# Three of the 25 expert tiles cut to 240 rows, with a plan that deals out halves

### Which function is being tuned?

```python
h = cat(tokens_of_images, txt)                  # 32 x 165 rows of 192
h = h + attention(layernorm(h))
x = layernorm(h)
x = x + self_attention(layernorm(x))            # of the block that is added to h
x = x + gelu(x @ mlp_w1 + mlp_b1) @ mlp_w2 + mlp_b2
xm = layernorm(x)                               # 5280 rows
logits = xm @ gate_w.T + gate_b                 # 4 experts, the best 2 of each row
gates = softmax(top_k(logits, 2))
for e in range(4):
    he = gelu(xm @ exp_w1[e] + exp_b1[e])       # 192 -> 768
    x = x + comb[:, e] * (he @ exp_w2[e] + exp_b2[e])
return h + x
```

### What was edited?

Tiles 22, 23 and 24 have 240 rows (2 parts) and the other 22 keep 480. Lists are taken as pairs of half tiles plus, where a list's rest is at most 240 rows, a single half. The late plan deals with eight lists instead of four: the pairs of the four experts first, then their singles; pairs beyond the 13 late full tiles are split into two of the last three tiles. All counts that engines wait for follow the new number of parts. In the diff below, the widths `n` are put in the same way in the operations that are left out (the scaling of rows on ScalarE, their low part on VectorE, the waits of the output), and `tri` and `expert_no` grow from 4 to 8 lists.

```diff
@@ -49,7 +49,11 @@
 
 EARLY_GROUPS = GROUPS - 5
 EARLY = -(-(EARLY_GROUPS * GT * TOPK - NE * (GT - 1)) // GT)
-TILES = (ROWS * TOPK) // GT + NE - 1
+FULL = (ROWS * TOPK) // GT
+HALVES = NE - 1
+TILES = FULL + HALVES
+LATE = FULL - EARLY
+LISTS = 2 * NE
 REGION = ROWS
 LIST_ROWS = NE * REGION + GT
 BLOCKS = LIST_ROWS // GT
...
+def parts_of(i):
+    return TG if i < FULL else TG // 2
+
+
+def rows_of(i):
+    return TB * parts_of(i)
+
+
+def parts_to(i):
+    return TG * min(i, FULL) + (TG // 2) * max(i - FULL, 0)
+
+
+def adds_to(i):
+    return sum(parts_of(j) for j in range(i % 2, i + 1, 2))
...
         def load_tile(i, at):
             start = sp.value_load(plan[0:1, 1, i:i + 1], min_val=0, max_val=LIST_ROWS - GT)
-            sp.dma_start(RT[:, at, :, :], listd[bass.ds(start, GT), :].rearrange("(a p) c -> p a c", p=TB)).then_inc(rows_in[at], 16)
+            sp.dma_start(RT[:, at, 0:parts_of(i), :],
+                         listd[bass.ds(start, rows_of(i)), :].rearrange("(a p) c -> p a c", p=TB)).then_inc(rows_in[at], 16)
 
...
             if i >= 4:
-                sp.wait_ge(y_ready, (i - 3) * TG)
+                sp.wait_ge(y_ready, parts_to(i - 3))
             load_b2(i)
...
         def add_tile(i):
-            for t in range(TG):
-                pool.wait_ge(y_ready, i * TG + t + 1)
+            for t in range(parts_of(i)):
+                pool.wait_ge(y_ready, parts_to(i) + t + 1)
                 if i == 0 and t == 0:
                     for b in range(XBUF):
                         pool.wait_ge(base_stored[b], 16 * ((GROUPS + XBUF - 1 - b) // XBUF))
                 if i > 0 and t == 0:
-                    pool.wait_ge(added[(i - 1) % 2], 16 * TG * ((i - 1) // 2 + 1))
+                    pool.wait_ge(added[(i - 1) % 2], 16 * adds_to(i - 1))
                 nc.gpsimd.indirect_dma_start(
...
-        def gelu(base, m, bias):
+        def gelu(base, m, bias, n=GT):
             act.wait_ge(up_ps, base + m + 1)
             act.wait_ge(hid_ready, base + m + 1)
-            nc.scalar.activation(GF[:, m % 3, :], PS[:, 2 + m % 2, 0:GT], ACT.Gelu, bias=bias, scale=1.0).then_inc(gelu_ready, 1)
+            nc.scalar.activation(GF[:, m % 3, 0:n], PS[:, 2 + m % 2, 0:n], ACT.Gelu, bias=bias, scale=1.0).then_inc(gelu_ready, 1)
...
 
         def row_hidden(i, at, ms):
-            base = (GROUPS + i) * KH
+            base, n = (GROUPS + i) * KH, rows_of(i)
             for m in ms:
                 dve.wait_ge(gelu_ready, base + m + 1 + 2)
-                steps.link(cp(GH[at][:, m, :], GF[:, m % 3, :]))
-                tt(GL[at][:, m, :], GF[:, m % 3, :], GH[at][:, m, :].bitcast(F32), ALU.subtract).then_inc(hid_ready, 1)
+                steps.link(cp(GH[at][:, m, 0:n], GF[:, m % 3, 0:n]))
+                tt(GL[at][:, m, 0:n], GF[:, m % 3, 0:n], GH[at][:, m, 0:n].bitcast(F32), ALU.subtract).then_inc(hid_ready, 1)
 
...
 
         def row_meta(i, at, q):
             dve.wait_ge(rows_in[at], 16 * q + 16)
-            steps.link(tt(cs4[:, :, :], RT[:, at, :, D:D + NE], one_hot[:, i, :].unsqueeze(1).to_broadcast([TB, TG, NE]), ALU.mult))
-            nc.vector.tensor_reduce(cs[:, i, :], cs4[:, :, :], AX_X, ALU.add)
-            cp(ids[:, i, :], RT[:, at, :, D + NE].bitcast(I32)).then_inc(meta_ready, 1)
-
-        def running_sum(counts):
-            steps.link(tt(ahead_m[:, :, :], tri[0:TB, :, :], counts[:, :].unsqueeze(1).to_broadcast([TB, NE, NE]), ALU.mult))
-            steps.link(nc.vector.tensor_reduce(ahead[:, :], ahead_m[:, :, :], AX_X, ALU.add))
-
-        def tiles_of_lists(comparison, from_tile):
-
-            steps.link(tt(jump[:, :], carry[:, :], region[:, :], ALU.subtract))
-            steps.link(tt(ntile_gt[:, :, :], jump[:, :].unsqueeze(2).to_broadcast([TB, NE, GROUPS]),
+            n = parts_of(i)
+            steps.link(tt(cs4[:, 0:n, :], RT[:, at, 0:n, D:D + NE], one_hot[:, i, :].unsqueeze(1).to_broadcast([TB, n, NE]), ALU.mult))
+            nc.vector.tensor_reduce(cs[:, i, 0:n], cs4[:, 0:n, :], AX_X, ALU.add)
+            cp(ids[:, i, 0:n], RT[:, at, 0:n, D + NE].bitcast(I32)).then_inc(meta_ready, 1)
+
+        def running_sum(counts, n):
+            m = lists_at[:, 0:n * n].rearrange("p (a b) -> p a b", a=n)
+            steps.link(tt(m, tri[0:TB, 0:n, 0:n], counts[:, :].unsqueeze(1).to_broadcast([TB, n, n]), ALU.mult))
+            steps.link(nc.vector.tensor_reduce(ahead[:, 0:n], m, AX_X, ALU.add))
+
+        def length_of_lists():
+            steps.link(tt(jump[:, 0:NE], carry[:, :], region[:, :], ALU.subtract))
+
+        def tiles_of_lists(to, comparison, from_tile):
+
+            steps.link(tt(ntile_gt[:, :, :], jump[:, 0:NE].unsqueeze(2).to_broadcast([TB, NE, GROUPS]),
                           tile_rows[:, from_tile:from_tile + GROUPS].unsqueeze(1).to_broadcast([TB, NE, GROUPS]), comparison))
-
-        def assign(lo, n):
-
-
-            steps.link(stt(jump[:, :], ntile[:, :], float(GT), region[:, :], ALU.mult, ALU.add))
-            steps.link(tt(passed[:, 0:n, :], tile_i[:, 0:n].unsqueeze(2).to_broadcast([TB, n, NE - 1]),
-                          ahead[:, 1:NE].unsqueeze(1).to_broadcast([TB, n, NE - 1]), ALU.is_ge))
-            steps.link(nc.vector.tensor_reduce(tile_expert[:, 0:n], passed[:, 0:n, :], AX_X, ALU.add))
-            cp(plan[:, 0, lo:lo + n], tile_expert[:, 0:n])
-            steps.link(tt(one_hot[:, lo:lo + n, :], tile_expert[:, 0:n].unsqueeze(2).to_broadcast([TB, n, NE]),
-                          expert_no[:, :].unsqueeze(1).to_broadcast([TB, n, NE]), ALU.is_equal))
-            steps.link(tt(chosen[:, 0:n, :], one_hot[:, lo:lo + n, :], jump[:, :].unsqueeze(1).to_broadcast([TB, n, NE]), ALU.mult))
-            steps.link(nc.vector.tensor_reduce(tile_start[:, 0:n], chosen[:, 0:n, :], AX_X, ALU.add))
+            steps.link(nc.vector.tensor_reduce(to[:, :], ntile_gt[:, :, :], AX_X, ALU.add))
+
+        def assign(lo, n, lists, to):
+
+            passed = lists_at[:, 0:n * (lists - 1)].rearrange("p (a b) -> p a b", a=n)
+            chosen = lists_at[:, 0:n * lists].rearrange("p (a b) -> p a b", a=n)
+            steps.link(tt(passed, tile_i[:, 0:n].unsqueeze(2).to_broadcast([TB, n, lists - 1]),
+                          ahead[:, 1:lists].unsqueeze(1).to_broadcast([TB, n, lists - 1]), ALU.is_ge))
+            steps.link(nc.vector.tensor_reduce(tile_expert[:, 0:n], passed, AX_X, ALU.add))
+            steps.link(tt(to, tile_expert[:, 0:n].unsqueeze(2).to_broadcast([TB, n, lists]),
+                          expert_no[:, 0:lists].unsqueeze(1).to_broadcast([TB, n, lists]), ALU.is_equal))
+            steps.link(tt(chosen, to, jump[:, 0:lists].unsqueeze(1).to_broadcast([TB, n, lists]), ALU.mult))
+            steps.link(nc.vector.tensor_reduce(tile_start[:, 0:n], chosen, AX_X, ALU.add))
             steps.link(tt(tile_start[:, 0:n], tile_start[:, 0:n], tile_rows[:, 0:n], ALU.add))
-            ts(plan[:, 1, lo:lo + n], tile_start[:, 0:n], float(LIST_ROWS - GT), None, ALU.min).then_inc(plan_ready, 1)
+            steps.link(ts(plan[:, 1, lo:lo + n], tile_start[:, 0:n], float(LIST_ROWS - GT), None, ALU.min))
 
         def plan_early():
 
-            tiles_of_lists(ALU.is_ge, 1)
-            steps.link(nc.vector.tensor_reduce(full[:, :], ntile_gt[:, :, :], AX_X, ALU.add))
-            running_sum(full)
-            steps.link(ts(ntile[:, :], ahead[:, :], -1.0, None, ALU.mult))
-            steps.link(ts(taken[:, :], ntile[:, :], float(EARLY), 0.0, ALU.add, ALU.max))
-            tt(taken[:, :], taken[:, :], full[:, :], ALU.min)
-            assign(0, EARLY)
+            length_of_lists()
+            tiles_of_lists(full, ALU.is_ge, 1)
+            running_sum(full, NE)
+            steps.link(ts(taken[:, :], ahead[:, 0:NE], -1.0, None, ALU.mult))
+            steps.link(ts(taken[:, :], taken[:, :], float(EARLY), 0.0, ALU.add, ALU.max))
+            steps.link(tt(taken[:, :], taken[:, :], full[:, :], ALU.min))
+            steps.link(stt(jump[:, 0:NE], ahead[:, 0:NE], -float(GT), region[:, :], ALU.mult, ALU.add))
+            assign(0, EARLY, NE, one_hot[:, 0:EARLY, :])
+            cp(plan[:, 0, 0:EARLY], tile_expert[:, 0:EARLY]).then_inc(plan_ready, 1)
 
         def plan_late():
 
-            tiles_of_lists(ALU.is_gt, 0)
-            steps.link(nc.vector.tensor_reduce(ntile[:, :], ntile_gt[:, :, :], AX_X, ALU.add))
-            steps.link(tt(full[:, :], ntile[:, :], taken[:, :], ALU.subtract))
-            running_sum(full)
-            steps.link(tt(ntile[:, :], taken[:, :], ahead[:, :], ALU.subtract))
-            assign(EARLY, TILES - EARLY)
+            length_of_lists()
+            tiles_of_lists(ntile, ALU.is_gt, 0)
+            steps.link(ts(jump[:, 0:NE], jump[:, 0:NE], float(GT // 2), None, ALU.subtract))
+            tiles_of_lists(full, ALU.is_gt, 0)
+            tt(left[:, 0:NE], full[:, :], taken[:, :], ALU.subtract)
+            steps.link(tt(left[:, NE:LISTS], ntile[:, :], full[:, :], ALU.subtract))
+            running_sum(left, LISTS)
```

(100 more changed lines are left out.)

### What did one profiled run look like?

How to read it: one execution, slowest core, us unless ns; L and a number is a source line. 1 busy time by engine, 2 the same in 40 slices (tenths; PEclk the granted TensorE clock), 3 DMA queues, 4 the chain that set the end, 5 groups by cost and what they waited for, 6 DMA issues and landing times.

```text
span 1334.5 us, 28572 instructions
## 1 busy us (share of the span) xinstructions
PE 1223.0 (92%) x9963; PEld 1043.9 (78%) x9963; DVE 979.7 (73%) x2685; ACT 709.0 (53%) x1636; POOL 413.6 (31%) x395
## 2 busy tenths in 40 slices
PE   7899989999999989999996899999988999999995
PEld 6677777777777777777775799998877998998995
DVE  5567777777867777777865678777786888788784
ACT  1355645555455645555456754455434655655652
POOL 2101110111101110111110137877575445345444
PEclk9999999999999999999999999999989999999998
DMA  2571022101221022101400524437556667666642
GB/s 102 139 189 56 10 62 62 54 25 44 62 60 55 8 62 62 54 27 42 100 16 3 200 53 86 86 72 191 162 121 161 161 186 165 167 180 163 175 110 31
DMA packets 96971, 125.64 MB, mean 94 GB/s; under 512 B 9526, under 2 KB 89175, under 8 KB 92927
## 3 DMA queue, kind: packets, MB, share of 16 engines
q1 hardware_dynamic: 72463, 103.05, 25.7%
q0 software_dynamic: 24432, 21.62, 10.9%
HBM read 71.25 MB, written 53.38 MB: 93 GB/s over the span
## 4 chain that ended last, share of the span: by engine, by line
PE 53%; DVE 19%; issue 14%; POOL 7%; ACT 4%; DMA 1%; another core or an unknown queue 0%; POOLq 0%; DVEq 0%; ACTq 0%; SPq 0%
PE PS L1532 44%; PE PS L1535 8%; POOL expert_rows L700 3%; POOL rs L634 2%; DVE st L1052 2%; DVE nb L1128 2%; DVE K L1140 1%; DVE XA L1063 1%; DVE mv L1055 1%; DVE Z L1063 1%; DVE H L1095 1%; ACT Q L830 1%; ACT XAT L754 1%; POOL out L688 1%; DVE ZS L1110 1%
## 5 line engine op out<-in xcount | busy, mean ns | idle before, releaser
L1532 PE MATMUL PS<-w2r,GH 128*120 (+1 forms) x864 | 257.6, 362 | 2.0 <-DVE GL L1302 1.5
L634 POOL TENSOR_TENSOR rs<-ve,minus_half 128x3 f32<-128x3 f32 (+1 forms) x80 | 58.8, 735 | 598.8 <-DVE ve L1057 598.8
L738 POOL DMA_INDIRECT out<-YO,ids x100 | 164.4, 1644 | 180.4 <-DVE flag L1485 161.2
L1532 PE MATMUL PS<-w2r,GL 128*120 (+1 forms) x864 | 217.1, 251 | 0.0
L779 ACT ACTIVATE PX<-PS,nb 128x165 f32<-128x165 f32 x576 | 175.2, 421 | 76.5 <-DVE nb L1128 72.8
L944 ACT ACTIVATE GF<-PS,b1c 128x480 f32<-128x480 f32 x216 | 142.3, 660 | 138.2 <-PE PS L1532 120.2
L1532 PE MATMUL PS<-XH,w1r 128*128 128x480 f32 x432 | 172.6, 400 | 15.7 <-ACT GF L944 8.4
L1532 PEld LDWEIGHTS PS<-w2r,GH 128*120 128x120 f32 x864 | 157.0, 182 | 5.0 <-DVE GL L1302 4.2
L1532 PEld LDWEIGHTS PS<-w2r,GL 128*120 128x120 f32 x864 | 159.2, 184 | 0.0
L1535 PE MATMUL PS<-ident,PX 128*128 128x128 f32 x864 | 134.5, 283 | 18.7 <-DVE PT L1133 12.0
L1128 DVE TENSOR_REDUCE nb<-PS 128x6 f32<-128x990 f32 x96 | 112.1, 1182 | 48.2 <-PE PS L1532 48.2
(11 more groups left out here) (252 smaller groups left out, 2375.1 us busy)
## 6 DMA issues: line engine op xcount, KB each, us to landing
w1r<-expert_w_parts SPq DMA_DIRECT2D x25, 1536.0 KB
expert_rows<-empty SPq DMA_DIRECT2D x45, 369.4 KB, 5.6
RT<-expert_rows SPq DMA_DIRECT2D x25, 369.4 KB
X<-x_scratch SPq DMA_DIRECT2D x11, 360.0 KB, 6.4
out<-X POOLq DMA_DIRECT2D x11, 360.0 KB, 5.6
XP<-in_patches SPq DMA_DIRECT2D x32, 108.0 KB
H<-in_txt SPq DMA_DIRECT2D x16, 192.0 KB, 3.8
out<-H SPq DMA_DIRECT2D x16, 192.0 KB
```

Of the source, the lines that this page charges most:

```text
L634: nc.gpsimd.tensor_tensor(rs[:, k - 1, 0:n], ve[:, k - 1, 0:n], eps_half[:, 0:n], ALU.pow).then_inc(rstd_ready[k - 1], 1)
L738: nc.gpsimd.indirect_dma_start(out[:, :], bass.IndirectOffsetOnAxis(ap=ids[:, i, t:t + 1], axis=0), YO[:, i % 2, t, :], None, bounds_check ...
L1532: return nc.tensor.matmul(o, l, r, start=start, stop=stop)
```

### How fast was the old version?

| | us |
|---|---|
| time, median of 3 (lowest to highest) | 1325.23 (1323.87 to 1330.1) |
| the profiled execution, its own time | 1336.29 |
| span of its trace | 1334.5 |
| TensorE busy | 1223.0 (92%) |
| VectorE busy | 979.7 (73%) |
| ScalarE busy | 709.0 (53%) |
| GpSimd busy | 413.6 (31%) |
| mean of one GELU, 128x480 | 0.66 |
| mean of one split step on VectorE, 128x480: cast, subtract | 0.43, 0.66 |
| mean of one scaled output on ScalarE, 120x192 | 0.42 |
| mean of one product of 64x128 by 64x165 in plain float | 0.31 |
| first to last operation of the late plan on VectorE | 1015.28 to 1018.72 |
| last VectorE operation of the kernel ends | 1321.0 |

### Did it help?

The edit saved 0.75% of the run time.

The changed kernel took 1316.81 us (median of 4 runs, 1316.47 to 1318.29), the kernel before, with one more run, 1327.01 us (1323.87 to 1330.1). The ratio is 0.9925, 95% interval 0.9897 to 0.9953: 10 us less (6 to 14). The profiled execution after took 1316.78 us (span 1314.9 us). That of before, with 1336.29 us, lay 9 us above the median of its kernel, so the two spans, 19.6 us apart, must not simply be subtracted. The traces are therefore compared by stretches that begin and end at the same event. One execution of the kernel before, taken beside the last experiment, was slow (1666.16 us at a mean granted clock of 0.65) and isn't counted anywhere.

A forecast was written before the change was run, and what follows sets the result against it. TensorE was taken to bound the expert turns; 7.0 + 1.1 + 6.8 + 3.8 - 2.8 - 1.5 = 14.4 us saved, 13.7 us with some loss elsewhere, gave 1311.5 us, range 1306 to 1317.

The forecast's parts named there:

- Width: In products under 256 columns the pace still follows the columns: 240 columns need about 0.12 us where 480 need 0.22.
- The rival, that narrow products fall to the pace of plain float: 240-column up products at 0.45 us each: 90 take 41 us instead of 20, about 1339 us; slower in all 0.03.
- Up products at 0.72 us a block, 4.3 us a tile: Half tiles' up products, two banks, each waiting for the GELU two before; saves 2.35 us three times, 7.0 us.
- Transposes and down products: On TensorE, half tiles save 1.1 us of transposes and 3.4 us of down products each in tiles 22 and 23, 6.8 us.
- The end after the last tile, 3.8 us for two fewer adds: Tile 24's scatter-adds, after a 2.91 us landing wait, follow at 1.91 us; two fewer save 3.8 us.
- The wait for the low part of tile 24, charged 2.8 us: Tile 24's row_low comes after all of tile 22's output, so TensorE waits about 2.8 us before its up products.
- the sum for the half tiles, 15.9 us: Forecast terms without the late plan's charge: 7.0 + 1.1 + 6.8 + 3.8 - 2.8 us.
- The late plan, charged 1.5 us: VectorE's late plan, 3.4 us, gets about ten more small operations, 2.2 us; charged 1.5 us as VectorE already runs behind.
- the forecast sum: All terms over the late tiles and late plan together: 7.0 + 1.1 + 6.8 + 3.8 - 2.8 - 1.5 = 14.4 us saved.
- allowance for other losses: Some loss elsewhere in the kernel, which takes the saving from 14.4 us to 13.7 us.

The follow-up runs named there:

- the last experiment: The changed kernel with the same operations of the late plan dealt out in three parts over turns 3, 4 and 5: 1310.90 us, ratio to the kernel before 0.9886.

### Why was the prediction partly right?

The forecast was 1311.5 us, 13.7 us less than before; the change measured 1316.8 us, 10 us less (6 to 14). The direction and the price of the half tiles were right; the price of the late plan was too small. The main cause of the measured gain is the shorter end: from the transposes of turn 20 to the end of the span the kernel before took 71.5 us and the changed one 56.5. Within that stretch the first scatter-add of tile 24 is issued 11.5 us earlier (46.2 us after those transposes instead of 57.7), and from that add to the end it takes 10.3 us instead of 13.8. The half tiles alone, with the old plan, gave 13.1 us (10.5 to 15.8). What kept the gain at 10 us is the new plan, which alone, with all tiles at 480 rows, cost 5.6 us (3.8 to 7.3).

- **Width.** The forecast said that 240 columns run at the pace of the columns, 0.12 us each, since 192-column products already did. Right: 0.11 us. The rival, that narrow products fall to the pace of plain float, fell with it.
- **Up products at 0.72 us a block, 4.3 us a tile.** Right in mechanism and size: 4.13 and 4.44 us, bound by the GELU two blocks before. For tile 24 it was 5.36 us: TensorE had stood idle for 2.39 us, and after five products at full pace it ran the next 15 at the low clock. Saved in all 6.1 us, not 7.0.
- **Transposes and down products**, 1.1 and 6.8 us: the forecast savings on tiles of 240 rows. As forecast, the transposes of a half tile took 0.34 to 0.38 us and its down products 3.4 us.
- **The end after the last tile, 3.8 us for two fewer adds.** The pace of 1.91 us and the wait of 2.9 us for a landing were right, and the saving behind the last tile's first add was 3.5 us. What was missed is how far this chain reaches. The forecast put only the last tile's adds on it. With half tiles the first outputs of tiles 21, 22 and 23 come 11.6 us apart instead of 14.2, those of 23 and 24 only 3.4, and the adds of the full tiles ahead, at 1.91 us each, with a landing between tiles, are not through: in all five traces with half tiles the first adds of tiles 22, 23 and 24 were issued after VectorE's flag, as the landing before them was still out. In the last 33 us the chain of adds, not TensorE, sets the end, which the two experiments named next show. Its lead is small: at tile 23 the output was ready 1.3 us before GpSimd could add it.
- **The wait for the low part of tile 24, charged 2.8 us.** It was there (2.39 us and the low clock, together 3.7 us of TensorE), but it wasn't on the path. With it taken away, by making that low part ahead of tile 22's output, TensorE ended 3.7 us sooner, and the end stretch stayed at 56.6 us; with two adds of tile 21 left out besides, it fell to 53.6. So the sum for the half tiles, 15.9 us, came close to the 15.0 of the trace in part by luck: it charges a cost that the path doesn't hold, in place of the adds that do.
- **The late plan, charged 1.5 us: the step that failed.** The forecast said that 2.2 us more of VectorE would cost 1.5. It noted that VectorE was behind there, and still counted a third of the addition as slack, where none was left. The old plan, one block of VectorE operations in turn 2 ahead of the split of tile 4's hidden values, already made TensorE wait 1.74 us, so all further time of the block comes out as wait: the plan grew from 3.4 to 6.0 us and the wait from 1.74 to 4.38. Behind that wait TensorE got the low clock, 2.0 us more, which the forecast hadn't priced. Together that is 4.7 us between the traces of before and after. In the kernel with half tiles and the old plan the low clock followed the short wait (1.91 us) as well, and there the new plan costs 2.9 us more. That it is the plan's place and not its work was shown by dealing out the same operations over turns 3 to 5, where VectorE waits anyway: TensorE's wait went, from the transposes of turn 2 to those of turn 4 it took 29.1 us instead of 35.0, and the kernel took 1310.9 us.

With 4.7 us in place of 1.5 the forecast sum would have been 11.2 us before any allowance for other losses, and with 2.9 us 13.0; both are inside the measured interval. The rest of the difference between the traces isn't the change's: all eight traces reach the transposes of turn 2 between 993.3 and 999.7 us.

### What carries over to other kernels?

Before pricing more work on a helper engine, look for a wait of the bounding engine behind the work that is already there: if there is one, the slack is spent and every further microsecond counts in full, and a longer wait can bring the low clock on top. Then put such work in pieces where the helper waits in each turn; here this was worth 5 to 6 us with not one operation less.

When the bounding engine's work is halved, redo the sum for the engine that ends each tile: the serial chain behind it (here 1.91 us an add and a landing of about 2.9 us between tiles) shrinks less, as the landing stays, and can become the bound. And when a profiled execution lies 9 us off its kernel's median, take a second trace before subtracting spans.

### What did the runs show of the hardware?

- The landing of a tile's last scatter-add held GpSimd for 2.7 to 3.1 us where little else moved (1291.83, 1298.13, 1304.58 in the change), and for up to 8.5 us in the steady turns, in which each tile has a weight load of 1.5 MB. That the load is what lengthens the wait wasn't tested.
- The low clock (products of 480 columns 0.40 us apart instead of 0.22) followed idle times of TensorE of 1.82 and 1.89 us in the first trace of the kernel before, of 1.91 us with the half tiles alone, and of 4.2 to 4.4 us in the four traces with the new plan in one block; ahead of tile 24, 2.39 us were followed by products of 240 columns 0.22 us apart instead of 0.11. It didn't follow 1.74 us in the second trace of the kernel before, nor 2.49 us in its first. So the length of the one idle time doesn't decide it alone.
- One execution had a pause of 6 us on ScalarE in turn 2 which the profile puts down to none of the core's engines. It isn't in the other seven traces, and what it was stays open.
